# Unread matmuls in the waits of eight layers, and query maxima turned as bf16, in a twelve-layer perceiver kernel

**Profiler page.** The page is one execution under the profiler, slowest core; times in us unless marked ns, Lnnn a source line. Parts: engine busy times, 40 slices in busy tenths (PEclk is TensorE's granted clock), DMA queues, the critical chain, the costliest instruction groups (busy, mean ns, idle before and its releaser), DMA issues.

```text
span 454.2 us, 7506 instructions; the slowest of 8 cores (451.4 to 454.2 us)
## 1 busy us (share of the span) xinstructions
PE 381.1 (84%) x2813; PEld 276.2 (61%) x2813; DVE 290.7 (64%) x733; ACT 193.2 (43%) x397; POOL 222.7 (49%) x247
## 2 busy tenths in 40 slices
PE   3798999999899879999969799999964537998477
PEld 1567998997744534688858465688843214674334
DVE  3889997888769874755343425665345489935353
ACT  3544455443239551465631433565633241214521
POOL 6956978686770040144449999644412179201000
PEclk9999999999999998999995999999975567999659
DMA  7729885000000002998000000000012000550000
GB/s 178 234 70 248 214 241 164 3 3 1 0 1 0 2 0 87 353 303 309 2 1 1 1 1 1 0 1 1 1 50 102 0 0 0 178 195 0 0 2 3
DMA packets 5797, 33.57 MB, mean 74 GB/s; under 512 B 1233, under 2 KB 2050, under 8 KB 4994
## 3 DMA queue, kind: packets, MB, share of 16 engines
q1 hardware_dynamic: 4992, 32.97, 23.8%
q10 hardware_dynamic: 770, 0.13, 0.2%
HBM read 32.96 MB, written 0.03 MB: 73 GB/s over the span
## 4 chain that ended last, share of the span: by engine, by line
PE 50%; DVE 28%; ACT 8%; issue 4%; DMA 4%; POOL 4%; SPq 0%; ACTq 0%; DVEq 0%; POOLq 0%
DVE room L2593 3%; PE banks L864 3%; DVE room L2588 3%; PE banks L799 3%; PE banks L1610 3%; PE banks L1626 2%; PE banks L1630 2%; DMA room<-in_l0x 2%; PE banks L244 2%; PE banks L1627 2%; PE banks L1611 2%; PE banks L1612 2%; PE banks L1589 2%; PE banks L1894 2%; DMA room<-in_ctx_rows 2%
## 5 line engine op out<-in xcount | busy, mean ns | idle before, releaser
L244 PE MATMUL banks<-ctx_hi 128*128 128x512 bf16 x277 | 72.1, 395 | 9.9 <-DVE room L2593 9.5
L1428 POOL TENSOR_TENSOR room<-room 128x768 bf16<-128x768 f32 (+1 forms) x24 | 40.7, 1694 | 68.7 <-ACT room L1467 40.4
L244 PEld LDWEIGHTS banks<-ctx_hi 128*128 128x128 bf16 x277 | 27.6, 106 | 37.9 <-issue 12.9
L1490 DVE TENSOR_REDUCE room<-banks 128x1 f32<-128x512 f32 x64 | 34.8, 585 | 22.6 <-PE banks L1589 22.1
L1466 ACT ACTIVATE room<-banks 128x768 bf16<-128x768 f32 (+1 forms) x32 | 27.7, 864 | 27.9 <-PE banks L1612 26.5
L505 POOL TENSOR_TENSOR room<-room 128x1792 f32<-128x1792 f32 x7 | 23.5, 3357 | 15.1 <-ACT room L695 15.1
L1610 PE MATMUL banks<-room,ctxT_hi 97*128 97x256 bf16 x104 | 28.5, 274 | 0.0
L1611 PE MATMUL banks<-room,ctxT_hi 96*128 96x256 bf16 x104 | 28.4, 273 | 0.0
L1612 PE MATMUL banks<-room,ctxT_lo 96*128 96x256 bf16 x104 | 28.1, 270 | 0.0
L1467 ACT ACTIVATE room<-banks 128x768 f32<-128x768 f32 (+1 forms) x32 | 27.5, 860 | 0.0
L588 DVE TENSOR_REDUCE room<-room 128x128 f32<-128x1792 f32 x8 | 26.7, 3333 | 0.3
(11 more groups left out here) (582 smaller groups left out, 934.6 us busy)
## 6 DMA issues: line engine op xcount, KB each, us to landing
room<-in_moe SPq DMA_DIRECT2D x1, 6144.0 KB, 30.6
room<-in_ctx_rows SPq DMA_DIRECT2D x9, 637.0 KB, 7.4
room<-in_ctx_T SPq DMA_DIRECT2D x8, 624.0 KB, 6.8
room<-in_moe SPq DMA_DIRECT2D x1, 4100.0 KB, 15.3
room<-in_l1s SPq DMA_DIRECT2D x1, 2048.0 KB, 9.8
room<-in_l1x SPq DMA_DIRECT2D x1, 1920.0 KB, 12.6
room<-in_l2x SPq DMA_DIRECT2D x1, 1920.0 KB, 35.3
room<-in_moe_b SPq DMA_DIRECT2D x1, 1024.0 KB, 7.9
```

Of the source, the lines that this page charges most:

```text
L244: g.nc.tensor.matmul(g.ps[:, bank, :], rows[:, 0:P], rows[:, 0:BANK], start=True, stop=True)
L1428: eng.tensor_tensor(pl[k % 3][:, 0:n, :], pf[k % 2][:, 0:n, :], ph[k % 3][:, 0:n, :], ALU.subtract).then_inc(sem, 1)
L1490: v.tensor_reduce(pm[:, u // 4, u % 4:u % 4 + 1], unit_bank(b, u)[:, 0:n], AX.X, ALU.max).then_inc(f["x_red"].sem, 1)
```

**Timings so far.**

| | before |
|---|---|
| median of 2 runs | 457.44 us (455.94 to 458.94) |
| profiled execution | 456.05 us |
| its span, slowest core (core 4) | 454.2 us |
| spans of the cores | 451.4 to 454.2 us |
| mean granted TensorE clock, core 4 | 0.917 |
| busy: PE, DVE, POOL, ACT | 84%, 64%, 49%, 43% |
| share of the chain that ended last: PE, DVE, ACT, DMA | 50%, 28%, 8%, 4% |

**Reference program.**

```python
def _L2_xattn_ref(x, cond, w_q, w_k, w_v, w_out, b_out):     # 16 heads of 64
    q, k, v = x @ w_q, cond @ w_k, cond @ w_v                # split in heads
    attn = jax.nn.softmax(jnp.einsum('bqhd,bkhd->bhqk', q, k) * scale, axis=-1)
    return jnp.einsum('bhqk,bkhd->bqhd', attn, v) @ w_out + b_out
...
x = x + _L1_xattn_ref(_layernorm(x), ctx_768, ...)           # layer 3
x = x + _L1_attn_ref(_layernorm(x), ...)                     # layer 4: 16 heads of 64
x = x + _L1_ffn_ref(_layernorm(x), ...)                      # layer 5: 8 experts
x = x + _L2_xattn_ref(_layernorm(x), ctx_768, ...)           # layer 6
x = x + _L2_attn_ref(_layernorm(x), ...)                     # layer 7: 16 heads of 8
x = x + _L2_ffn_ref(_layernorm(x), ...)                      # layer 8: quantized 128x128
x = x + _L3_xattn_ref(_layernorm(x), ctx_768, ...)           # layer 9: top 32 of the keys, S4D, MLP
x = x + _L3_attn_ref(_layernorm(x), ...)                     # layer 10: 1 - tanh^2 weights
x = x + _L3_ffn_ref(_layernorm(x), ...)                      # layer 11: top 2 of 8 experts
```

**Modification.** Three edits:

1. `m`, the maxima of the wide cross-attentions, becomes bf16, and `max_T` multiplies with `ident_bf`, a bf16 copy of the identity. GpSimd makes that copy in `pool_late`, in layer 2. The layers 3 and 6 share the code.
2. `fill` calls are added in the waits and the tails of `cross_attention` (2, 4 and 9 behind the last weighted sums, values and output), layer 4 (1, 6, 4, 2 inside, the one before the output becomes 2, the tail 9 instead of 4), `narrow_self` (1, 2, 8, 2, 3, 1 inside, 15 at the end of layer 7 and 9 at that of layer 10), layer 8 (1 and 10), the first steps of layer 9 (1, 1, 4) and its tail (14 instead of 6), and layer 11 (1 behind the transpose). That is 133 more in all: 15 each in layers 3 and 6, 19 in layer 4, 32 in layer 7, 11 in layer 8, 14 in layer 9, 26 in layer 10, 1 in layer 11.
3. Nothing is removed, and no wait changes.

```diff
@@ pool_late
         ln(p.memset(g.cT_hi[96:97, :], 1.0))
+        ln(p.tensor_copy(g.ident_bf, g.ident))
@@ cross_attention
-    m = [tmp.take(UB) for _ in range(2)]
+    m = [tmp.take(UB, BF16) for _ in range(2)]
@@
-                i = t.matmul(MT[:, P * u:P * u + P], m[b % 2][:, u:u + 1], g.ident, start=True, stop=True)
+                i = t.matmul(MT[:, P * u:P * u + P], m[b % 2][:, u:u + 1], g.ident_bf, start=True, stop=True)
@@
         weighted(NG - 2)
         weighted(NG - 1)
+        fill(g, 2, 1)
         values(NBLK - 1)
+        fill(g, 4, 1)
         output(NBLK - 1)
+        fill(g, 9, 1)
@@ layer_l1_self
         ln1["pe"](e)
+        fill(g, 1, 1)
         e.wait_ge(ln1["ready"].sem, ln1["ready"](1))
...
+        fill(g, 6, 2)
         pe_T(e, f["b_P0"], 0)
+        fill(g, 4, 2)
         pe_T(e, f["b_P1"], 1)
+        fill(g, 2, 2)
         e.wait_ge(f["b_v0_sb"].sem, f["b_v0_sb"](1))
         e.wait_ge(f["b_v1_sb"].sem, f["b_v1_sb"](1))
         weighted(0)
         weighted(1).then_inc(f["b_o"].sem, 1)
-        fill(g, 1, 0)
+        fill(g, 2, 0)
...
-        fill(g, 4, 0)
+        fill(g, 9, 0)
@@ narrow_self
         ln1["pe"](e)
+        fill(g, 1, 6)
...
         t.matmul(g.ps[:, 1, 0:P], g.xnT, wvT, start=True, stop=True).then_inc(f["n_v"].sem, 1)
+        fill(g, 2, 6)
...
+        fill(g, 8, 6)
         if soft:
...
         pe_T(e, f["n_P1"], 1)
+        fill(g, 2, 5)
...
         i.then_inc(f["n_o"].sem, 1)
+        fill(g, 3, 5)
...
         t.transpose(g.ps[:, 2, 0:S], orow, g.ident[0:S, 0:S]).then_inc(f["n_oT"].sem, 1)
+        fill(g, 1, 5)
...
         t.matmul(g.ps[0:S, 3, 0:D], oT, woT, start=True, stop=True).then_inc(f["n_y"].sem, 1)
+        fill(g, 15 if soft else 9, 5)
@@ layer_l2_quant
         t.transpose(g.ps[:, 2, 0:S], xn, g.ident[0:S, 0:S]).then_inc(f["t_aT"].sem, 1)
+        fill(g, 1, 5)
...
         t.matmul(g.ps[0:S, 3, 0:D], aT, wq, start=True, stop=True).then_inc(f["t_y"].sem, 1)
+        fill(g, 10, 5)
@@ layer_l3_cross
         ln1["pe"](e)
+        fill(g, 1, 6)
...
         t.matmul(g.ps[:, 4, 0:S], wq, g.xnT[:, 0:S], start=True, stop=True).then_inc(f["k_q"].sem, 1)
+        fill(g, 1, 6)
...
         i.then_inc(f["k_qk"].sem, 1)
+        fill(g, 4, 6)
...
-        fill(g, 6, 0)
+        fill(g, 14, 0)
@@ layer_l3_moe
         ln1["pe"](e)
+        fill(g, 1, 3)
```

More of the change, by code:

```diff
@@ L2864, in build @@
         g.ident, g.ones, g.blk = (sb(n, [P, P])[:, :] for n in ("ident", "ones", "blk"))
+        g.ident_bf = sb("ident_bf", [P, P], BF16)[:, :]
         g.causal, g.tri_mul, g.tri_add, g.scratch, g.fold = (sb(n, [P, S])[:, :] for n in ("causal", "tri_mul", "tri_add", "mask_scratch", "fold"))
```

**Estimate beforehand.** Bounds: TensorE in layers 3 and 6, TensorE at half clock in layer 4 and layer 11's start, an engine-to-engine chain in layers 7 to 10. Gains 13.9 less 1.7 gave 443.9, with part of the runs' spread 444.5 us; range 440.5 to 450.

**After the run.** Faster: a run takes 2.5% less time than it did.

| | before | after |
|---|---|---|
| median of all runs | 458.07 us (455.94 to 460.38, 10 runs) | 446.45 us (445.43 to 447.98, 11 runs) |
| ratio | | 0.9751 (95%: 0.9728 to 0.9773) |
| profiled execution | 456.05 us, span 454.2 (core 4) | 446.89 us, span 444.8 (core 0) |
| median core of each die | 452.8 and 452.8 us | 442.1 and 442.2 us |
| mean granted clock by core | 0.917 on core 4 | 0.975 to 0.988 |

The kernel is 2.5% faster. First the cores: us from the first to the last instruction, and clock.

What follows compares the result with a forecast made beforehand.

Steps and rivals of the forecast that it cites:

- The clock stays up in layers 4, 7, 8, 10, 11: Fills keep the clock at 1.00 there and at layer 9's start; layer 4's projections take about 3.3 us.
- The turn, 0.42 each: `max_T` in layers 3 and 6: bf16 saves 0.42 us in each of 8 runs, 3.4 in all.
- Layers 4 to 6, 2.8 and three turns: Layers 4, 5 and layer 6's start gain 2.8 us, capped by GpSimd's queue; further `max_T` runs gain 0.42 each.
- the wait forecast for TensorE, 2.0 us: Layer 6: TensorE newly idles about 2.0 us for GpSimd's low half, ahead of the first low-half products.
- Layer 8, 0.3: Layer 8's two matmuls and the next layer's transpose gain 0.3 us at the upper clock.
- Layers 10 and 11, 1.8 and 1.6: Layer 10 gains 1.8 us, as layer 7 but starting at the upper clock; layer 11 gains 1.3 plus 0.3.
- One clock fall on the slowest core, 1.7: One low stretch of some 3.4 us, like that of 172 to 175 us, costs up to half, 1.7.
- Rival 1: Clock falls again in about half of the low stretches, fills behind a fall are late: 449 us; chance 0.2.
- Rival 2: Fills are themselves the delay: clock falls as before, fills run at 0.43 us: 471 us; chance 0.03.
- Rival 3: Denser matmuls pull the clock down in layers 3 and 6; 0.87 costs 15 us, 457 or more; chance 0.03.
- Rival 4: Only the turn counts, since the chains wait for other engines anyway: 452.7 us; chance 0.06.
- faster: Whole kernel beyond two per cent, 448.3 us: chance 0.80, from the main case and 0.4 of rival 1, less some 0.04.

Runs made afterwards that it cites:

- spread: Changed kernel with the fifth S4D product's three GpSimd instructions moved from layer 5 to between GpSimd's low halves in layer 6; 444.15 us, ratio 0.973.
- after_again: The changed kernel once more, unedited, measured on the same chip as two further versions of it; 445.16 us, ratio 0.9751 to the kernel before.
- tails_only: Changed kernel with only the long fills at layer ends and cross-attention tails, those inside layers 4 and 7 to 11 dropped; 455.03 us, ratio 0.9954.
- best: `spread` with more fills, 12 for 8 behind layer 5 and 23 for 12 in a wait of layer 2; 443.81 us, ratio 0.9708.
- turn_only: The kernel before with the bf16 turn of the maxima alone and none of the added fills; 456.35 us, ratio 0.9979.
- no_l4: Changed kernel with the fills of layer 3's tail and layer 4 as in the kernel before; 450.16 us, ratio 0.9851.
- split4_fill: Changed kernel with S4D products four in layer 5 (for five), four in layer 9 (for three), and 38 fills for 18 in layer 9's wait; 451.78 us, one run.

**Why the prediction was right, and where it was off.**

The forecast was 444.5 us, by a clock that stays up: 12.2 us off the profiled execution's 456.05, and 0.6 on for the median above it. It came to 446.45, inside the case's own range of 440.5 to 447 by half a microsecond; the medians are 11.6 apart, the two profiled executions 9.2. Point by point:

- **The clock stays up in layers 4, 7, 8, 10, 11.** Right, on all eight cores; the projections of layer 4 take 3.79 us for the "about 3.3" of the prediction (0.118 each and not 0.102; the reason is open). Layer 7's step was 2.6 and measured 2.54, layer 9's 1.9 and 1.83.
- **The turn, 0.42 each.** Right in mechanism, over-sized. From its start to that of the next matmul 0.53 us became 0.20, so 0.33: 2.6 for 8 turns, not 3.4. The step that failed is the price of the two records left. I took 0.055 us each, the difference between two shapes; they have one stationary column each and are 0.10 apart. In the timeline of core 4, layer 6:

```profile
278.90 0.27 PE L1597 MATMUL banks<-ident_bf,room 128*1 128x128 bf16 x2
279.10 0.60 PE L245 MATMUL banks<-ctx_hi 128*128 128x512 bf16 x2
```

- **Layers 4 to 6, 2.8 and three turns.** This term was mis-sized most: 4.06 against 2.63. Up to the first low-half products the step holds nearly to the number: TensorE reads them at 287.44, 5.66 us ahead of the earlier trace rows, and layer 4 had begun 2.87 us earlier (233.83 for 236.70), so 2.79 is gained up to there, where I had 2.55. GpSimd's queue sets that time, as forecast, and its low half follows the S4D products with no idle time. But the wait forecast for TensorE, 2.0 us, is 0.31: less gain was due (3.73 in layer 4 for 4.2: the projections take 3.79 for 3.3), and 0.78 of it has gone into the layernorm's held row. The step that failed is the one behind it. I let the three other turns (1.26) and a VectorE wait of 0.25 be gained there, 1.5 in all, and it is 2.63 - 2.79 = -0.16: VectorE's own low half, now at the same time as GpSimd's, is held for 1.6 us, and TensorE waits 1.16 for VectorE where I had no wait at all. So the sum had the right place and nearly the right cap by GpSimd's queue, and left out that VectorE is held by it. `spread` parts the two and gets 1.5 back.
- **Layer 8, 0.3.** It was 0.16, and that is its two matmuls, 0.09 each. The third part, the next layer's transpose, stands in the table's layer 9. It takes 0.1 less but comes 0.15 late, for the ten fills, which were to fit, don't quite: from the start of `x_normed` to the transpose 0.63 us pass (347.90 to 348.53) where 0.48 passed before.
- **Layers 10 and 11, 1.8 and 1.6.** They were 1.42 and 1.25. In layer 11 I counted 1.3 for the `up` records of the earlier trace rows as if nothing else could become the bound. On core 4's chain they are almost gone; a line of VectorE and ScalarE has taken their place:

```profile
427.22 0.43 DVE room L2809
...
427.74 0.52 ACT room L2782
...
428.30 0.44 PE banks L2745 x2
```

  In layer 10 the 0.4 is two of the fills. Behind the second transpose the weighted sums followed at once in the kernel before, and now two fills stand between them on the chain, for 0.43 us. The 0.2 taken off for that in layers 4 and 7, where ScalarE's copy covers a part, was too little here. The chain before, then after:

```profile
428.55 0.69 PE banks L1724 x2
429.23 1.85 PE banks L2088 x32
```
```profile
418.05 0.44 PE banks L1728 x2
418.49 0.43 PE banks L245 x2
```

- **One clock fall on the slowest core, 1.7.** The size came true by luck, the place and the cause didn't. In the layers that the fills cover none happened. But core 0 was 1.28 us later at layer 3 than core 4 had been before: 0.78 of it in layer 2, where its low stretch lasts 6.8 us for 3.4, and 0.5 earlier, where nothing was changed. It lost 0.38 more in layer 3: 1.66 together. Within one execution the cores differ by up to 4 us at this place (172.7 to 176.6 us in `after_again`), so another execution can give another number. 11.15 less this is 9.5, and the span fell by 9.4. So the distance to the forecast of 12.2 is the 2.75 of the mis-sized terms.
- **The rivals.** Rival 1 (the clock falls again) is what `tails_only` does; with all fills it doesn't happen in those stretches. Rival 2 shows in single places only, behind a fall. Rival 3 didn't come: the page's clock row reads 9 all through layers 3 and 6. The 13/16 of the rule on a peak current (the Trainium skill, "TensorE: Matmul & The Clock Gate", Part 1) would read 8 there; this kernel's trace doesn't agree with it. Rival 4 is refuted by layer 7's chain.
- **The chances.** 0.80 for "faster" doesn't follow from its parts: 0.68 + 0.4 x 0.2 - 0.04 is 0.72.

**What stays open.** Why the clock falls ahead of layer 3 on some cores and not on others in the same execution isn't settled; more fills there took it from seven cores of eight to none, in the one profiled execution of `best`, while a fall of another kind, at 80.6 us, stayed. Which of VectorE's instructions a GpSimd instruction holds I did not map out: of those seen, the low half, the layernorm's last row and the scaling were held, the last two with an end 0.08 and 0.04 us behind GpSimd's. Whether VectorE holds GpSimd as well was not looked for. A version without the last meeting, that of the layernorm (0.8 us), was not tried.

**What to carry to other kernels.**

Unread matmuls pay where they cover every wait of a chain and the clock stays up all through it; half of them can be worse than none in a layer (layers 8 and 11 of `tails_only`), for behind a fall each takes twice its time and may be what the chain waits for. When a stage gets faster, look at the engine whose queue stays as long as it was, and not only for who waits for it: look at which instructions of VectorE now fall into the time of a long one of GpSimd. And with eight cores, read a change by the duration of each layer on each core; a total of the slowest core hides 1.5 us.

**What the runs showed of the hardware that I had not expected.**

- VectorE's instructions can be held while one of GpSimd runs: 0.95 to 2.55 us beside one of 1.99, 0.34 to 1.12 beside one of 1.27, and 0.25 to 4.55 beside one of 4.56. On the chain the last costs 3.8 us by itself, and 11.5 with the clock fall behind it.
- The same program at the same place keeps the clock on one core and loses it on another: layer 4 is 20.8 or 22.2 us in `turn_only` and `no_l4`, layer 6 60.5 or 62.0 in `spread`, layer 9 67.6 or 72.7 in `split4_fill`. These are two values, with little in between.
- A bf16 matmul with one stationary column and 128 moving ones takes 0.10 us of the stream (0.20 for the turn's two), twice what the shape's difference from a longer one had suggested.
